# Queries projected in five parts instead of three, the first state on GpSimd, the last three row groups scaled on VectorE

### What does this kernel compute?

```python
q = _heads(x @ Wq, B, L, nh, hd)                      # B=16, L=512, 16 heads of 16
out_short = _attention(q, k_s, v_s, decay_bias)
out_long = _attention(q, k_l, v_l, None)
out = alpha * out_short + (1.0 - alpha) * out_long
x = _layernorm(x + out @ Wo)

def step(c, xt):                                      # over the 16 sequences
    ft = sigmoid(xt @ wf.T + c @ uf.T + bf)
    it = sigmoid(xt @ wi.T + c @ ui.T + bi)
    gt = tanh(xt @ wc.T + c @ uc.T + bc)
    return ft * c + it * gt
h = tanh(einsum('tbi,oi->tbo', x, wo) + c_final @ uo.T + bo)
out = _layernorm(x + h)
```

### Which lines change?

The queries of sequences 2 to 15 come in four parts (2-4, 5-8, 9-12, 13-15), split in quarters 3, 15, 31 and 47 and projected in quarters 4, 16, 32 and 48. GpSimd makes the first state in quarter 5 in place of VectorE in quarter 7. In the end, for the last three groups, GpSimd makes no shift, and VectorE subtracts the mean and multiplies in one instruction in place of ScalarE's scaling.

```diff
-Q_PARTS = [(0, 2), (2, 9), (9, 16)]
+Q_PARTS = [(0, 2), (2, 5), (5, 9), (9, 13), (13, 16)]
+PART_IN = {4: 1, 16: 2, 32: 3, 48: 4}
...
-    second[4] += [("q", (1, 0)), ("q", (1, 1))]
-    second[22] += [("q", (2, 0)), ("q", (2, 1))]
+    for n, part in PART_IN.items():
+        second[n] += [("q", (part, 0)), ("q", (part, 1))]
...
-        xq_in, xq_h, xq_l = sb("xq_in", [P, KC, 7 * NQ]), ...
+        xq_in, xq_h, xq_l = sb("xq_in", [P, KC, 4 * NQ]), ...
...
-                if b == 3:
-                    load_queries(2)
+                if b in (3, 6, 10):
+                    load_queries({3: 2, 6: 3, 10: 4}[b])
             for g in range(len(GROUPS)):
-                sp.wait_ge(ended, g + 1)
+                if g < len(GROUPS) - THREE:
+                    sp.wait_ge(ended, g + 1)
+                else:
+                    sp.wait_ge(ended_last, g - (len(GROUPS) - THREE) + 1)
...
+            def first_state():          # GpSimd, in quarter 5
+                pool.wait_ge(small_in, 4 * 16)
+                for k in range(KC):
+                    pool.tensor_scalar(c_all[:, k, :], c_all[:, k, :], c_cols[:, k:k + 1], 1.0, ALU.mult, ALU.mult).then_inc(state_set, 1)
+                pool.wait_ge(state_set, 2)
+                pool.tensor_scalar(st_h, c_all[:, :, :], 1.0, 1.0, ALU.mult, ALU.mult).then_inc(state_set, 1)
+                pool.wait_ge(state_set, 3)
+                pool.tensor_tensor(st_l, c_all[:, :, :], st_h.bitcast(F32), ALU.subtract).then_inc(state_set, 1)
...
+            pool.memset(c_all[:, :, :], 2.0).then_inc(memsets, 1)
...
+                if n == 5:
+                    first_state()
...
                     pool.tensor_tensor(rstd2[:, at], veps2[:, at], consts[:, 1:2].to_broadcast([P, THREE]), ALU.pow).then_inc(rstd2_step, 1)
+                    if g == len(GROUPS) - 1:
+                        continue
...
-                if n in (3, 21):                       # ScalarE and VectorE alike
-                    split_xq(1 if n == 3 else 2)
+                if n + 1 in PART_IN:
+                    split_xq(PART_IN[n + 1])
...
-            for g in range(2 * len(GROUPS)):           # ScalarE's scaling
+            for g in range(2 * len(GROUPS) - THREE):
...
-                if step == 2:                          # VectorE, in quarter 7
-                    dve.memset(c_all[:, :, :], 2.0).then_inc(state_set, 1)
-                    dve.wait_ge(state_set, 2)
-                    for k in range(KC):
-                        dve.tensor_scalar(c_all[:, k, :], c_all[:, k, :], c_cols[:, k:k + 1], None, ALU.mult).then_inc(state_set, 1)
-                    dve.wait_ge(state_set, 4)
-                    dve.tensor_copy(st_h, c_all[:, :, :]).then_inc(state_set, 1)
-                    dve.wait_ge(state_set, 5)
-                    low(st_l, c_all[:, :, :], st_h).then_inc(state_set, 1)
...
+            dve.wait_ge(rstd2_step, 4 * (len(GROUPS) // THREE - 1) + 2)
+            for g in range(len(GROUPS) - THREE, len(GROUPS)):
+                n = rows_of(g)
+                dve.scalar_tensor_tensor(xo[0:n, g, :], xo[0:n, g, :], mv2[0:n, g, 0:1], rstd2[0:n, g:g + 1].to_broadcast([n, H]), ALU.subtract,
+                                         ALU.mult).then_inc(ended_last, 1)
```

More of the change, by code:

```diff
@@ L150, in build @@
         wq_h, wq_l = sb("wq_h", [P, KC, H], F32R), sb("wq_l", [P, KC, H], F32R)
-        xq_in, xq_h, xq_l = sb("xq_in", [P, KC, 7 * NQ]), sb("xq_h", [P, KC, 7 * NQ], F32R), sb("xq_l", [P, KC, 7 * NQ], F32R)
+        xq_in, xq_h, xq_l = sb("xq_in", [P, KC, 4 * NQ]), sb("xq_h", [P, KC, 4 * NQ], F32R), sb("xq_l", [P, KC, 4 * NQ], F32R)
         probs = sb("probs", [P, P_RING, L])
@@ L191, in build @@
             "summed", "tanh_done", "added_pool", "added_dve", "stats2_step", "rstd2_step", "ended"))
+        ended_last = sem("ended_last")
         stored, half_added = map(sem, ("stored", "half_added"))
@@ L314, in deviation @@
                 pool.tensor_tensor(rstd[:, :], veps[:, :], consts[:, 1:2], ALU.pow).then_inc(rstd_step, 1)
-            pool.wait_ge(memsets, 2)
+            pool.memset(c_all[:, :, :], 2.0).then_inc(memsets, 1)
+            pool.wait_ge(memsets, 3)
             pool.memset(rstd[:, :], 0.0).then_inc(memsets, 1)
@@ L335, in _ @@
                     split_x(b + 1, 1)
+                if n == 5:
+                    first_state()
                 if quarter == 2 and b + 1 < B:
-                    for part in (1, 2):
+                    for part in range(1, len(Q_PARTS)):
                         if b + 1 == Q_PARTS[part][0]:
@@ L576, in bias_and_state @@
                     dve.wait_ge(rows_set, 1)
-                    dve.tensor_scalar(state[:, :], state[:, :], 2.0, None, ALU.mult).then_inc(state_set, 1)
-                if step == 2:
-                    dve.memset(c_all[:, :, :], 2.0).then_inc(state_set, 1)
-                    dve.wait_ge(state_set, 2)
-                    for k in range(KC):
-                        dve.tensor_scalar(c_all[:, k, :], c_all[:, k, :], c_cols[:, k:k + 1], None, ALU.mult).then_inc(state_set, 1)
-                    dve.wait_ge(state_set, 4)
-                    dve.tensor_copy(st_h, c_all[:, :, :]).then_inc(state_set, 1)
-                    dve.wait_ge(state_set, 5)
-                    low(st_l, c_all[:, :, :], st_h).then_inc(state_set, 1)
+                    dve.tensor_scalar(state[:, :], state[:, :], 2.0, None, ALU.mult).then_inc(rows_set, 1)
             def find_least(u):
@@ L656, in _ @@
                     split_weight(SPLIT_IN[n])
-                if n in (3, 21):
-                    split_xq(1 if n == 3 else 2)
+                if n + 1 in PART_IN:
+                    split_xq(PART_IN[n + 1])
                 if n == 0:
                     rate_distances()
-                if n in (2, 5, 7):
-                    bias_and_state((2, 5, 7).index(n))
+                if n in (2, 5):
+                    bias_and_state((2, 5).index(n))
                 if n and n % 4 == 0:
@@ L800, in work_on @@
                     if arg == 0:
-                        pe.wait_ge(rows_set, 1)
-                        pe.wait_ge(state_set, 6)
+                        pe.wait_ge(rows_set, 2)
+                        pe.wait_ge(state_set, 4)
                     else:
```

### What did one profiled run look like?

How to read it: one execution, slowest core, us unless ns; L and a number is a source line. 1 busy time by engine, 2 the same in 40 slices (tenths; PEclk the granted TensorE clock), 3 DMA queues, 4 the chain that set the end, 5 groups by cost and what they waited for, 6 DMA issues and landing times.

```text
span 579.0 us, 13106 instructions; the slowest of 8 cores (576.5 to 579.0 us)
## 1 busy us (share of the span) xinstructions
PE 541.5 (94%) x4820; PEld 384.4 (66%) x4820; DVE 446.8 (77%) x1126; ACT 329.9 (57%) x806; POOL 299.4 (52%) x423
## 2 busy tenths in 40 slices
PE   8999989999999999999999999999999999998760
PEld 7666656677667776767767766767767666765540
DVE  2886878788887868778787878778787878788745
ACT  3666656566554746655566556665566555655424
POOL 0665564755555454645655454745565455534204
PEclk9999989999999999999999999999999999999965
DMA  6910420010101001010101001010101000000002
GB/s 147 263 60 1 107 72 2 1 38 1 38 1 39 1 2 38 1 38 2 37 1 38 2 3 36 2 37 1 38 1 37 2 1 2 2 1 2 1 0 72
DMA packets 11148, 16.95 MB, mean 29 GB/s; under 512 B 1296, under 2 KB 5968, under 8 KB 11088
## 3 DMA queue, kind: packets, MB, share of 16 engines
q1 hardware_dynamic: 10544, 15.73, 9.7%
q10 hardware_dynamic: 544, 0.39, 0.3%
HBM read 15.08 MB, written 1.05 MB: 28 GB/s over the span
## 4 chain that ended last, share of the span: by engine, by line
PE 79%; DVE 10%; ACT 5%; issue 3%; DMA 1%; POOL 1%; SPq 0%; ACTq 0%; POOLq 0%; DVEq 0%
PE work L722 31%; PE work L830 20%; PE out_ps L847 10%; PE scores_ps L821 10%; ACT probs L411 3%; PE scores_ps L854 2%; PE work L732 2%; DMA x_in<-in_xT 1%; DVE least L597 1%; PE work L730 1%; PE work L736 1%; DVE probs L594 1%; DVE turned L605 1%; PE scores_ps L722 1%; DVE vals L500 1%
## 5 line engine op out<-in xcount | busy, mean ns | idle before, releaser
L299 POOL TENSOR_SCALAR probs<-probs,inverse,small 128x512 f32<-128x512 f32 x256 | 202.3, 795 | 213.6 <-DVE inverse L601 212.9
L416 ACT ACTIVATE turned<-work 128x512 f32<-128x512 f32 x128 | 76.5, 597 | 186.0 <-PE work L830 185.5
L830 PEld LDWEIGHTS work<-ident_sb,probs 128*128 128x128 f32 x1024 | 108.6, 141 | 72.9 <-issue 69.9
L830 PE MATMUL work<-ident_sb,probs 128*128 128x128 f32 x1024 | 146.6, 281 | 3.8 <-POOL probs L299 2.8
L605 DVE COPY turned<-work 128x512 f32<-128x512 f32 x128 | 87.5, 684 | 29.4 <-PE work L830 29.4
L411 ACT ACTIVATE probs<-probs,least 128x512 f32<-128x512 f32 x128 | 91.2, 714 | 2.7 <-DVE least L594 2.3
L411 ACT ACTIVATE probs<-scores_ps,least 128x512 f32<-128x512 f32 x128 | 87.0, 684 | 6.3 <-DVE least L597 6.3
L594 DVE CUSTOM_DVE_ANT_0 probs<-scores_ps,dist_sb 128x512 f32<-128x512 f32 x128 | 85.3, 685 | 6.4 <-PE scores_ps L821 5.8
L597 DVE TENSOR_REDUCE least<-scores_ps 128x1 f32<-128x512 f32 x128 | 83.8, 676 | 3.6 <-PE scores_ps L821 2.8
L847 PE MATMUL out_ps<-turned,vals 128*32 128x128 f32 x2048 | 69.2, 275 | 7.4 <-DVE turned L605 4.1
L821 PE MATMUL scores_ps<-keys,q_pairs 32*128 32x512 f32 x512 | 73.8, 646 | 0.7 <-ACT keys L392 0.7
(11 more groups left out here) (150 smaller groups left out, 701.2 us busy)
## 6 DMA issues: line engine op xcount, KB each, us to landing
x_in<-in_xT SPq DMA_DIRECT2D x16, 512.0 KB, 3.6
xq_in<-in_xq SPq DMA_DIRECT2D x2, 448.0 KB, 10.3
x<-in_x_own SPq DMA_DIRECT2D x1, 896.0 KB, 6.1
out<-xo SPq DMA_DIRECT2D x7, 128.0 KB, 1.7
x<-in_uc SPq DMA_DIRECT2D x1, 768.0 KB, 9.8
xo<-in_wx SPq DMA_DIRECT2D x1, 768.0 KB, 14.7
raw<-in_wk SPq DMA_DIRECT2D x2, 256.0 KB, 6.3
raw<-in_wv SPq DMA_DIRECT2D x1, 512.0 KB, 4.5
```

The source lines that it names most:

```text
L299: pool.tensor_scalar(probs[:, u % P_RING, :], probs[:, u % P_RING, :], inverse[:, u % 8:u % 8 + 1], share, ALU.mult, ALU.mult).then_inc(no ...
L416: act.activation(turned[:, u % T_RING, :, :].rearrange("p c n -> p (c n)"), bank_of(("turn", u)), ACT.Copy).then_inc(emptied[BANKS["turn", ...
L830: last = pe.transpose(dst[:, P * c:P * c + P], probs[:, u % P_RING, P * c:P * c + P], ident_sb[:, :])
```

### How long did it take before?

| what | value |
|---|---|
| time, median of 3 runs | 581.36 us (580.57 to 582.0) |
| the profiled execution's own time | 580.82 us |
| its span, slowest core (4) | 579.0 us |
| spans of the eight cores | 576.5 to 579.0 us |
| PE busy | 541.5 us (94%) |
| DVE busy | 446.8 us (77%) |
| ACT busy | 329.9 us (57%) |
| POOL busy | 299.4 us (52%) |
| share of the chain that ended last: PE, DVE, ACT | 79%, 10%, 5% |

### What happened to the run time?

The edit hardly moved the run time (-0.27%).

The changed kernel takes 579.54 us (median of 10 runs) where the kernel before takes 580.79 us beside it (10 runs). The ratio is 0.9973, 95% interval 0.9962 to 0.9984: about 1.6 us less, between 0.9 and 2.2 us. Three of the changed kernel's ten runs, in which one die ran slower throughout, are in its median (the other seven have 579.36 us) and, like all such runs, left out of every ratio here.

A forecast was written before the change was run, and what follows sets the result against it. TensorE was taken to bound the query stretch, busy 58.70 of 60 us from 90 to 150 us. Plus 0.5 (queries), minus 0.6 (state and splits), minus 0.8 (end) gave about minus 0.9 us: 580.5 us, range 577.8 to 582.3.

The forecast's parts named there:

- middle term: State and splits: VectorE loses 2.3 us in quarter 7 and half its quarter 3 query split; counted as minus 0.6 us.
- Queries: Query products: twenty-four matmuls (4.9 us) become forty-eight narrower ones (5.4 us), plus 0.5 us on TensorE.
- quarter 4: Quarter with the first query part: becomes 1.1 us shorter, which the later quarters repay.
- The step behind it: 50 to 90 us: TensorE busy 37.55 of 40, so VectorE's work returns little beyond idle time, 1.8 us awaiting GpSimd.
- The wait for the load of x: GpSimd waited 3.09 us for a load of x, TensorE 1.8 us for GpSimd; the change leaves that load in place.
- End: Kernel's end: 0.5 us of shift steps and 1.6 us of scalings become 1.1 to 1.2 us on VectorE; minus 0.8 us.
- The other side: Quarters 7 and 8: TensorE's clock stays high, some 2 us more off, 578.5 us; faster by over 0.3% had chance 0.34.

### Why was the prediction right, and where its middle term was not?

The prediction was 580.5 us from 581.36 us, 0.9 us less, with the time most likely within 0.3%. Measured was a ratio of 0.9973 (0.9962 to 0.9984), 1.6 us less and on the faster side of what was called most likely, at 579.54 us and well within its range of 577.8 to 582.3 us. The direction and the range held; of the three terms one was met, one was met by errors that cancel, and one was far too small. A quarter is one of the 64 steps of the loop, counted from 0 and measured from one first score product to the next.

**The main cause.** The time went down because VectorE no longer makes the first state. With that part alone in the kernel before, the time fell by 1.45 us (ratio 0.9975, 0.9965 to 0.9985) and quarter 8 fell from 9.30 to 7.07 us. The new scaling at the end alone gave 1.0 us (0.9983, 0.9974 to 0.9993), and the four smaller query parts alone gave nothing that can be told from zero (1.0003, 0.9994 to 1.0012).

**Queries: predicted 0.5 us more, measured 0.55 us more in the quarters and 0.2 us in the time.** The forecast was that twenty-four products of 448 columns become forty-eight narrower ones. Its sum was met by luck, by terms that err against each other. In the quarters that got a part, the twelve products take 1.4 us, at 0.12 us each and not 0.11, and another 0.7 us goes to VectorE's split of that part, 1.05 us long at the end of the quarter ahead. With the splits four quarters earlier, behind which VectorE has less to do, quarter 16 fell from 9.85 to 9.14 us and the ratio to 0.9945. The same kind of term was missed on the other side: quarter 22, freed of its part, gave back 3.47 us, of which its twelve products of 0.204 us are some 2.5 us. And quarter 4, where 1.1 us less was forecast, gave 1.62 us.

**First state: predicted 0.6 us less, together with the smaller split of quarter 3; measured 1.45 us in the time.** This is the term that was mis-sized. The step behind it said that TensorE is nearly full from 50 to 90 us, 37.55 of 40 us, so that work taken from VectorE gives back no more than the idle rest. Of the 2.45 us of idle time in that row it took off the 1.77 us of a wait for GpSimd, and some 0.6 us was left. The row was read on core 4, the slowest. There the clock had fallen to half for 3.4 us after the wait for GpSimd, and slow matmuls count as busy. The same stretch on core 0, at full clock throughout:

```profile
50.00:90.00 40.00, 36.88 (x346) 25.64 (x346) 30.59 (x74) 24.46 (x60) 21.70 (x29) 1.00 0.23 65
```

It has 3.12 us of idle time, and the wait for GpSimd in it is 0.89 us. That leaves 2.23 us, and as much on core 7, where the two are 4.82 and 2.58 us; the quarter gave back 2.24 us. That the two agree so well is partly chance, as small waits of other quarters are in the idle time too, but done on a core at full clock the same reckoning would have come near. Cut to quarter 8, it is plainer still. This is the quarter on core 4 and then on core 0, both in the kernel before (stretch, then PE, PEld, DVE, ACT and POOL busy, granted clock, DMA):

```profile
80.37:88.92 8.55, 8.26 (x70) 5.13 (x69) 7.07 (x18) 5.02 (x12) 4.54 (x6) 0.90 0.21 63
```

```profile
78.69:88.00 9.31, 7.46 (x70) 4.92 (x69) 7.83 (x18) 5.02 (x12) 5.29 (x7) 1.00 0.22 58
```

At full clock TensorE was idle for 1.85 of 9.31 us, 1.60 us of it in one wait for VectorE's copy of the values; at the lower clock the same quarter looks 97% full. On core 0 of the changed kernel:

```profile
77.70:84.77 7.07, 7.07 (x69) 4.86 (x68) 5.67 (x13) 4.88 (x12) 5.24 (x7) 1.00 0.24 76
```

All of it is busy, and VectorE does 2.16 us less in it. It was VectorE's time and not the single bank that the copy empties: with the same VectorE work placed behind that copy, the time was the same as before (1.0002), and the wait stood 1.91 us long ahead of the weighing instead.

Not all of that arrives in the time. With the state alone moved the quarters 8 and 10 add up to 1.87 us less, and the time gave 1.45 us (its interval reaches from 0.9 to 2.0, so the two are not apart beyond the noise). A core whose clock falls in quarter 7 has less to gain: in the kernel before, its quarter 8 was only 8.03 and 8.55 us long, and nearly without the wait of 1.60 us. The times of the single executions are in line with this. Where the slowest core had a mean clock of at most 0.975, as only cores with the fall in quarter 7 have in these two profiles, it spanned a median of 579.4 us before (10 of 28 executions) and 579.1 us with the state alone moved (4 of 12); in the others it was 579.1 and 577.4 us. So the forecast of 0.6 us was not far off for such cores, and it missed that they are not always the last. Added up from the three single parts the whole would be 2.3 us; the measured 1.6 us has an interval up to 2.2, and each part's own is 0.5 us or more to either side, so this difference is not settled. Why quarter 10 is 0.36 us longer wherever GpSimd makes the state was not tried.

**The wait for the load of x: forecast to stay, and it stayed.** GpSimd waits in quarter 7 for the load of x of sequence 3, and it still waited 1.8 to 3.2 us after the change. It was, however, worth more than anything in the change: with that load put ahead of the loads of the core's own rows in the changed kernel, the ratio fell from 0.9973 to 0.9927, some 2.7 us. Quarter 7 then lasted 7.14 to 7.17 us on every core, where it had lasted 7.8 to 10.5 us.

**End: predicted 0.8 us less, measured 1.0 us.** This term was right, in its mechanism too. The chain of two small GpSimd instructions and three ScalarE instructions became three VectorE instructions of 1.27 us in all, estimated at 1.1 to 1.2 us. The forecast allowed for the stores to hold back a part of it, and nothing of that shows: 6.25 us from the last statistics to the end became 5.18 us.

**The other side** was the forecast's chance that TensorE's clock stays high after the wait for GpSimd, for some 2 us more. The clock still fell there on one core of the changed kernel where it had fallen on two, and that one core, at 578.3 us against 573.7 to 576.0 us for the others, set the end. But this fall is not the only one. On every core the clock also falls behind the last quarter, and for how long differs. From 16 to 28 us after the start of the last quarter, core 3 and then core 2 of the changed kernel:

```profile
550.84:562.84 12.00, 9.16 (x36) 6.66 (x34) 5.06 (x12) 1.77 (x5) 0.29 (x1) 0.66 0.00 0
549.13:561.13 12.00, 7.32 (x36) 4.92 (x34) 5.98 (x15) 2.24 (x7) 0.31 (x1) 0.81 0.00 0
```

The same 36 matmuls keep TensorE busy for 9.16 us at a mean clock of 0.66 and for 7.32 us at 0.81, and by then VectorE has done less. From the start of the last quarter to the end core 3 takes 43.5 us and the others 42.2 to 42.5 us. So of the 3.4 us by which core 3 is behind the median of the others, some 2.2 us are its quarter 7 and 1.1 us are the end. In the kernel before, five of the eight cores have such a long end (44.1 to 44.8 us against 43.3 to 43.5 us), and core 4, the slowest, has the longest. Core 7 waited longest in quarter 7 without a fall of the clock there, took the most time of all in the quarters 7 and 8 together (19.17 us, where core 4 took 18.36 us), has a short end, and spans 578.0 us against 579.0 us. The forecast did not have this second fall, and what decides its length was not tried.

The Trainium skill, page TensorE: Matmul & The Clock Gate, Part 1, says that the gate gives the array either 1.2 or 2.4 GHz by how busy it has been. The traces agree as to the two levels: the eight score products of quarter 8 took 1.95 us on core 4 of the kernel before, at a granted clock of 0.50, and 1.14 us on core 0, at 1.00.

```profile
80.37 1.95 PE L821 MATMUL scores_ps<-keys,q_pairs 32*128 32x512 f32 x8
```

### What carries over to other kernels?

Before TensorE is called full over a stretch, read the stretch on a core at full clock and cut it to one period of the loop: 37.5 of 40 us on a core with a fallen clock hid a quarter that was 20% idle on the others. In a loop where two engines are both near their limit, look for the single period that carries extra set-up work, and move that work to an engine with a wait in an earlier period; moving it behind the first consumer that waits only moves the wait. Splitting a preparation into more parts spreads its load, but each part needs a place behind which the engine that prepares it is not already late: the place was worth 0.6 to 0.7 us a part here, about half as much as the products themselves. And in a kernel that ends with its slowest core, look at where the cores differ: here they did so in one wait and in the end, and removing the wait gave more (2.7 us) than the whole change (1.6 us).

### What did the runs show of the hardware?

VectorE's conversion of the state, 128x128 from float32 to the high part, took 1.19 us in the kernel before and 0.23 us when it stood 1.4 us later. In the first case GpSimd's subtraction with two inputs from SBUF ran beside it all the time, on core 0:

```profile
80.13 1.26 POOL L286 TENSOR_TENSOR x_l<-x_in,x_h 128x512 fp32r<-128x512 f32 x1
```

In the second (core 1, with the same VectorE work put behind the copy of the values) that instruction had ended at 81.41 us, and it was VectorE's products ahead of the conversion that had become long, 1.28 us for two where it was 0.51 us:

```profile
80.35 1.28 DVE L582 TENSOR_SCALAR c_all<-c_all,c_cols 128x64 f32<-128x64 f32 x2
81.67 0.23 DVE L584 CAST st_hl<-c_all 128x128 fp32r<-128x128 f32 x1
```

In the kernel before the conversion took 1.19 or 1.20 us on seven cores and ended 0.08 us behind GpSimd's subtraction on core 0. On core 3 the two started together, at 81.73 us: there the conversion took 0.23 us, and GpSimd's subtraction 1.35 us in place of 1.26. So of VectorE's 2.3 us for the state about 1 us was most likely waiting for GpSimd, as it moved with GpSimd's instruction; no run left that instruction out. The Trainium skill, page GPSIMD Engine Reference, section Specifications, says that GpSimd's SBUF interfaces are shared with VectorE, with contention with VectorE's instructions in a two-port performance mode or with two inputs from SBUF. The rows fit it if the conversion and the products, which have one input of this size each, ran in such a mode; no run here shows the mode.

The length of a wait alone does not decide whether the clock falls: on core 4 of the kernel before it fell after TensorE had waited 1.77 us, and on core 7 it stayed at full speed after 2.58 us. First core 4, then core 7:

```profile
76.91 1.38 PE L830 MATMUL work<-ident_sb,probs 128*128 128x128 f32 x8 [1.77 <-POOL probs L299]
77.43 1.38 PE L830 MATMUL work<-ident_sb,probs 128*128 128x128 f32 x8 [2.58 <-POOL probs L299]
78.56 0.48 PE L722 MATMUL work<-wv_h,x_h 128*128 128x512 f32 x1
```
